# Layer 0 of a graph network: one scatter per row of edges instead of one per item

### What is the reference?

```python
rows, cols = (A_indices[0], A_indices[1])
gathered = x[cols] * A_values[:, None]
h = jax.ops.segment_sum(gathered, rows, num_segments=m)
h = jnp.einsum('md,od->mo', h, W)
mean = jnp.mean(h, axis=0)
var = jnp.var(h, axis=0)
h = (h - mean) * jax.lax.rsqrt(var + BN_EPS) * gamma + beta
return jax.nn.relu(h)
```

### Which lines change?

Items of one row are now added in a ring of 64 row slots (`z_rows`), at slot row modulo 64, and each row is scattered once. The vector engine's eviction becomes an add of PSUM onto the slot, whose number comes from a register; the index column of the slot is written for each item. ScalarE clears a slot for each item number, once the scatter of 64 rows before has landed in it. A row's scatter waits until 50 items from the row's own number on are out (`r + NB + 1`), whichever items the row has in fact.

```diff
@@ -52,7 +52,7 @@
 QUADS = ITEMS // 4
 ROWS4 = (ROWS + 3) // 4
 LAST4 = ROWS - 4 * (ROWS4 - 1)
-RING1, RING3 = 128, 64
+RING0, RING1, RING3 = 64, 128, 64
 KEEP = (NBT * (D + L3W) - RING3 * L3W) // D
 KEEP2, BACK2 = 6, (6, 16, 32, NBT)
 NODE_BATCH = (4, 4, 2, 4)
@@ -101,7 +101,7 @@
         blk_row = sb("blk_row", [1, LEAD + META], I32)
         row_row = sb("row_row", [1, LEAD + META], I32)
         G = sb("G", [P, RING, 256])
-        idx = sb("idx", [P, RING], I32)
+        idx = sb("idx", [P, RING0], I32)
         oh = sb("oh", [P, RING, 128])
         ident, ones, iota = sb("ident", [P, P]), sb("ones", [P, P]), sb("iota", [P, P])
         ones_b = sb("ones_b", [P, P], BF16)
@@ -179,7 +179,7 @@
         src_b = G[:, :, 0:P].bitcast(I32)
         same = msg[:, :, 0:P]
         scaled = pre_s[:, :, 0:P]
-        z_out = view(1024, [RING, P])
+        z_rows = big[:, 8192:8192 + RING0 * P].rearrange("p (r f) -> p r f", f=P)
 
         setup_at = [16000]
 
@@ -242,7 +242,7 @@
         scattered = [sem(f"scattered{k}") for k in range(COPIES)]
         x_back = attr_in[13:16]
         sums_in, SUMS_BEFORE = attr_in[8:13], 16 * (ITEMS // RING)
-        EDGE = [Phase("l0", "idx_ready oh_ready t_done ev_done row_done w_done same_ready dup_done spare_done sum_done out_ready"),
+        EDGE = [Phase("l0", "idx_ready oh_ready t_done ev_done row_done w_done same_ready dup_done spare_done sum_done out_ready slot_clear"),
                 Phase("l1", "oh_ready agg_done acc_done t_done ev_done e_done e_ready"),
                 Phase("l2", "oh_ready t_done ev_done eg_done pre_done add_done sil_done gate_done "
                             "t2_done ev2_done m_done msg_done agg_done acc_done"),
@@ -713,20 +713,20 @@
             barrier(pool)
             ph = EDGE[0]
 
-            def scatter(turn, k, i, uses):
-
-                if k % GROUP == 0:
-                    held(pool, ph["idx_ready"], uses[0])
-                held(pool, ph["out_ready"], i + 1)
-                held(pool, scattered[k % COPIES], uses[1])
+            def scatter(r, k, free):
+
+                held(pool, ph["out_ready"], ITEMS if isinstance(r, int) and r == ROWS - 1 else upto(r + NB + 1, ITEMS))
+                held(pool, scattered[k % COPIES], free)
                 pool.indirect_dma_start(sums[k % COPIES], bass.IndirectOffsetOnAxis(ap=idx[:, k:k + 1], axis=0),
-                                        z_out[:, k, :], None, compute_op=ALU.add).then_inc(scattered[k % COPIES], 16)
-            with pool.Fori(0, ITEMS // RING) as turn:
-                for k in range(RING):
-                    scatter(turn, k, turn * RING + k,
-                            (turn * 2 + k // GROUP + 1, turn * (16 * RING // COPIES) + 16 * (k // COPIES + 1)))
+                                        z_rows[:, k, :], None, compute_op=ALU.add).then_inc(scattered[k % COPIES], 16)
+            whole = ROWS // RING0 * RING0
+            with pool.Fori(0, whole - RING0 + 1, RING0) as turn:
+                for k in range(RING0):
+                    scatter(turn + k, k, turn * (16 // COPIES) + 16 * (k // COPIES + 1))
+            for r in range(whole, ROWS):
+                scatter(r, r - whole, 16 * (r // COPIES + 1))
             for k in range(COPIES):
-                pool.wait_ge(scattered[k], 16 * (ITEMS // COPIES + 1))
+                pool.wait_ge(scattered[k], 16 * ((ROWS - k + COPIES - 1) // COPIES + 1))
             barrier(pool)
             for c in range(5):
                 z = big[:, NBT * 128 + c * 1280:NBT * 128 + (c + 1) * 1280].rearrange("p (b f) -> p b f", f=128)
@@ -1137,7 +1137,18 @@
                             act.wait_ge(ph["sum_done"], n - 4 - 3)
                         a.activation(scaled[:, s % 4, :], bank[2 + s % 2][:, 0:P], ACT.Copy,
                                      scale=w_it[:, bass.ds(n - 4, 1)]).then_inc(ph["w_done"], 1)
-                edge_steps(act, 4, lambda turn: None, body)
+                    if live(0):
+
+                        if live(RING0):
+                            act.wait_ge(scattered[k % COPIES], turn * (16 // COPIES) + 16 * (k // COPIES + 2 - RING0 // COPIES))
+                        a.activation(z_rows[:, k % RING0, :], iota[:], ACT.Copy, scale=0.0).then_inc(ph["slot_clear"], 1)
+                for k in range(RING0):
+                    body(k, k, 0, lambda lag: k >= lag)
+                with act.Fori(RING0, ITEMS - RING0 + 1, RING0) as turn:
+                    for k in range(RING0):
+                        body(turn + k, k, turn, lambda lag: True)
+                for k in range(4):
+                    body(ITEMS + k, k, ITEMS, lambda lag: k < lag)
                 barrier(act)
 
             def edges2():
@@ -1514,6 +1525,10 @@
 
                 link(v.tensor_scalar(to_spare[:], src_it[:], -1.0, iota_p[:, 0:1], ALU.mult, ALU.add))
                 link(v.tensor_scalar(to_spare[:], to_spare[:], float(NBT * P), None, ALU.add))
+                regs = [dve.alloc_register(f"zrow{k}") for k in range(RING)]
+
+                def top(turn):
+                    dve.load(regs, row_row[0:1, bass.ds(turn + (LEAD - 6), RING)])
 
                 def body(n, k, turn, live):
                     if live(0):
@@ -1531,11 +1546,16 @@
                                         ALU.is_equal).then_inc(ph["same_ready"], 1)
                     if live(6):
                         s = (k - 6) % RING
+                        slot = dve.snap(regs[k], min_val=0, max_val=ROWS - 1) % RING0
+                        dve.wait_ge(ph["slot_clear"], n - 6 + 1)
+                        dve.wait_ge(ph["spare_done"], n - 6 + 1)
+                        v.tensor_tensor(idx[:, bass.ds(slot, 1)], spare[:, s:s + 1], src_it[:, bass.ds(n - 6, 1)],
+                                        ALU.add).then_inc(ph["idx_ready"], 1)
                         dve.wait_ge(ph["sum_done"], n - 6 + 1)
-                        if live(6 + RING):
-
-                            dve.wait_ge(scattered[s % COPIES], turn * (16 // COPIES) + 16 * ((k - 6) // COPIES - 1))
-                        v.tensor_copy(z_out[:, s, :], bank[4 + s % 2][:, 0:P]).then_inc(ph["out_ready"], 1)
+                        dve.wait_ge(ph["idx_ready"], n - 6 + 1)
+                        if not (isinstance(n, int) and n == 6):
+                            dve.wait_ge(ph["out_ready"], n - 6)
+                        v.tensor_tensor(at(z_rows, slot), bank[4 + s % 2][:, 0:P], at(z_rows, slot), ALU.add).then_inc(ph["out_ready"], 1)
                     if live(1):
                         s = (k - 1) % RING
                         dve.wait_ge(ph["same_ready"], n - 1 + 1)
@@ -1549,19 +1569,7 @@
                         v.scalar_tensor_tensor(out=spare[:, s:s + 1], in0=dup[:, s:s + 1], scalar=0.0,
                                                in1=to_spare[:, bass.ds(n - 2, 1)], op0=ALU.is_gt,
                                                op1=ALU.mult).then_inc(ph["spare_done"], 1)
-                    if k % GROUP == 1 and (not isinstance(n, int) or 1 < n <= ITEMS + 1):
-
-
-                        h = ((k - 1) // GROUP - 1) % 2
-                        cols = slice(h * GROUP, (h + 1) * GROUP)
-                        if not isinstance(n, int) or n > RING:
-
-                            for c in range(COPIES):
-                                dve.wait_ge(scattered[c], n * (16 // COPIES) - (16 // COPIES) * 13)
-                        dve.wait_ge(ph["spare_done"], n - 1)
-                        v.tensor_tensor(idx[:, cols], spare[:, cols], src_it[:, bass.ds(n - GROUP - 1, GROUP)],
-                                        ALU.add).then_inc(ph["idx_ready"], 1)
-                edge_steps(dve, 6, lambda turn: None, body)
+                edge_steps(dve, 6, top, body)
                 barrier(dve)
 
             def edges2():
```

### What did one profiled run look like?

One profiled execution on the slowest core, in us unless ns is written; L12 is line 12 of the kernel. 1 busy time (PEld: TensorE's weight loads), 2 busy tenths in 40 slices (PEclk: granted clock), 3 DMA queues, 4 the chain that ended last, 5 costly groups with the idle time before them and its releaser, 6 DMA issues. The chain is left out here.

```text
span 5325.2 us, 110376 instructions
## 1 busy us (share of the span) xinstructions
PE 4151.9 (78%) x21433; PEld 3144.2 (59%) x21434; DVE 3457.7 (65%) x11120; ACT 1880.3 (35%) x5420; POOL 3746.1 (70%) x3284
## 2 busy tenths in 40 slices
PE   2888888888884477777777899989998678878887
PEld 2666666666663355555555677777777556555556
DVE  6656656556563633333334788888887688888886
ACT  2322222222221222222222434434443455555553
POOL 1788888888885377777772377777776277777772
PEclk9655555555555776677778999999999888888889
DMA  5666665565566255555554466666665232323232
GB/s 171 104 90 92 90 88 93 88 93 88 93 89 123 67 181 179 183 178 181 175 181 148 147 202 198 194 197 198 198 197 171 78 57 56 56 56 57 56 56 58
DMA packets 789714, 666.80 MB, mean 125 GB/s; under 512 B 409613, under 2 KB 678892, under 8 KB 787475
## 3 DMA queue, kind: packets, MB, share of 16 engines
q0 software_dynamic: 211152, 281.46, 26.2%
q1 hardware_dynamic: 575478, 380.15, 25.2%
q10 hardware_dynamic: 2812, 2.00, 0.1%
HBM read 463.96 MB, written 230.86 MB: 130 GB/s over the span
## 5 line engine op out<-in xcount | busy, mean ns | idle before, releaser
L722 POOL DMA_INDIRECT sums<-work,idx x832 | 1288.5, 1549 | 324.0 <-issue 178.0
L1491 DVE TENSOR_TENSOR x_and_big<-psum,x_and_big 128x129 f32 (+2 forms) x2496 | 828.5, 332 | 720.7 <-PE psum L856 496.1
L754 POOL DMA_INDIRECT G<-table,src_it x832 | 859.9, 1034 | 324.9 <-issue 253.2
L754 POOL DMA_INDIRECT G<-table,work x782 | 770.4, 985 | 268.7 <-issue 235.9
L754 POOL DMA_INDIRECT x_and_big<-table,work x782 | 760.5, 973 | 273.8 <-issue 227.4
L891 PE MATMUL psum<-work 128*128 128x128 f32 x1664 | 625.1, 478 | 196.1 <-DVE work L1538 169.0
L1138 ACT ACTIVATE work<-psum,work 128x128 f32<-128x128 f32 x832 | 305.8, 368 | 1070.3 <-PE psum L883 1070.1
L891 PEld LDWEIGHTS psum<-work 128*128 128x128 f32 x1664 | 409.2, 305 | 385.5 <-DVE work L1538 381.7
L985 PE MATMUL psum<-x_and_big,oh 128*128 x1664 | 520.6, 468 | 122.7 <-DVE x_and_big L1678 110.5
L883 PE MATMUL psum<-x_and_big,work 128*128 x1664 | 585.7, 454 | 0.1
L1530 DVE TENSOR_SCALAR work<-G,src_it 128x128 f32<-128x128 int32 x832 | 274.6, 330 | 390.5 <-PE psum L891 383.9
(11 more groups left out here) (240 smaller groups left out, 7468.0 us busy)
## 6 DMA issues: line engine op xcount, KB each, us to landing
e_pre<-work SPq DMA_DIRECT2D x208, 512.0 KB
work<-e_pre SPq DMA_DIRECT2D x208, 512.0 KB
G<-e_meta SPq DMA_DIRECT2D x832, 64.0 KB, 3.1
work<-e_a SPq DMA_DIRECT2D x832, 32.0 KB
e_a<-in_edge_attr_dram SPq DMA_DIRECT2D x51, 488.0 KB
sums<-work,idx POOLq DMA_INDIRECT x832
G<-table,src_it POOLq DMA_INDIRECT x832
sums<-x_and_big POOLq DMA_DIRECT2D x4, 3264.0 KB
```

The costliest lines, as they stand in the source:

```text
L722: pool.indirect_dma_start(sums[k % COPIES], bass.IndirectOffsetOnAxis(ap=idx[:, k:k + 1], axis=0), z_out[:, k, :], None, compute_op=ALU.ad ...
L754: pool.indirect_dma_start(to, None, tab, bass.IndirectOffsetOnAxis(ap=of[:, n:n + 1], axis=0)).then_inc(quad_in[n // 4 % 4], 16)
L1491: v.tensor_tensor(to, ps, to, ALU.add).then_inc(EDGE[layer]["acc_done"], 1)
```

### How fast was the old version?

| | before |
|---|---|
| time, median of 3 runs | 5324.88 us (5322.28 to 5328.58) |
| profiled execution, its own time | 5326.85 us |
| its span | 5325.2 us |
| first and last scatter of layer 0 start | 141.8 and 1682.1 us |
| from 1000 to 1200 us: PE, DVE, ACT, POOL busy | 165.36, 119.53, 58.45, 167.07 us |
| from 1000 to 1200 us: granted TensorE clock, DMA share | 0.51, 0.60 |
| from 1800 to 1850 us: granted TensorE clock | 0.74 |

### Faster or slower?

The kernel now needs 6.4% more time.

The changed kernel took 5668.26 us (5663.27 to 5669.73), the kernel before 5326.48 us: ratio 1.064, 95% interval 1.0628 to 1.0651, 342 us more.

What follows compares the result with a forecast made beforehand. The vector engine's loop in layer 0, at 1.74 + 0.29 = 2.03 us per item against GpSimd's 1.85, was taken as the bound. So 832 x 2.03 = 1689 us replace 1542, 147 us more: 5470 us, range 5300 to 5545.

Steps and rivals of the forecast that it cites:

- the period was the whole price of the loop: Layer 0 item loop: 832 x 2.03 = 1689 us replace 1542, 147 us more.
- register work for the ring slot: Vector engine, layer 0, between comparison L1530 and eviction: counted per item within the 0.29 us added to the loop.
- which loop takes over: Layer 0: the vector engine's loop from one L891 to the next rises to 2.03 us, above GpSimd's 1.85.
- its terms: Layer 0 loop per item at the half clock: 1.74 us before plus 0.29 us added, 2.03 us.
- The 1.74 us: Layer 0, half clock: unhindered time from one third matmul (L891) to the next, before the change.
- The added part: Layer 0 loop: index write, its wait and register work, with a later-starting dependent add, 0.29 us in all per item.
- what takes no time: Layer 0: no clock rise expected, ScalarE's slot clear (some 0.3 us) has room, the add costs the copy's 0.29 us.
- The gain from 50 scatters fewer: Layer 0, GpSimd still the bound: 782 scatters for 832 save at most about 50 x (1.85 - 1.4) = 22 us.
- The rival that was named: Layer 0: full clock, loop 1.44 us, GpSimd stays the bound, about 5303 us; faster by over 0.2% had chance 0.17.

### Why was the prediction wrong?

**The main cause of the loss.** The vector engine's loop, which ran a little faster than GpSimd before, became the bound of layer 0. It lost in two ways: the index write of each item was put between the comparison and the add, which makes the period 2.04 us against the 1.85 us of a scatter, and the head of each turn of 16 items, where 16 registers are loaded, takes another 3.77 us. 832 x 2.04 + 51 x 3.77 = 1889 us stand against 832 x 1.853 = 1542 us (from the first scatter before to the end of the last): 347 us, and the 342 us that the change costs once the ends of the two stretches are counted (15 us before the first scatter on the one side, 4 and 6 us on the other). With the index write alone moved ahead of the comparison the kernel took 5317.88 us in one run, with the load started at a multiple of four words as well 5311.47 us, against 5325.66 us for the kernel before beside them. So the index write inside the loop decides: without it the slow load hides, though only just, as a turn of the vector engine then took 29.63 us against 29.65 us for 16 scatters.

**The step that failed: the period was the whole price of the loop.** The prediction gave 5470 us (5300 to 5545), and 5668.26 us were measured. It replaced 1542 us by 832 x 2.03 and left out the register load at the top of each turn, although the diff adds it. It names "register work for the ring slot" and prices only what goes with an item. The head of a turn measured 51 x 3.77 = 192 us, and 5470 us became 5668 us. The load took 3.79 us, where the same load of 16 registers takes 1.10 us in layer 1, since its first word is that of item - 6, which is no multiple of four. With the load started at item - 8, and 20 registers, it took 1.45 us, a turn 34.06 us instead of 36.41, and the kernel 5546.63 us. With no load at all, where the slot comes from the item number and items of one row are not added together, a turn took 32.33 us and the kernel 5458.45 us. That this is within 12 us of the 5470 forecast is partly luck: 0.81 us at the head of each turn stayed without the load (51 x 0.81 = 41 us, its cause open), and each item took 0.07 us less (58 us). The Trainium skill, "Runtime: NRT & Kernel Launch", section "Instruction fetch mechanics", puts a register load at about 200 ns for each register, on a page that speaks of loads from HBM, where the one here reads SBUF; by that figure 16 registers would be an estimated 3.2 us. The trace agrees roughly for a start that isn't at a multiple of four words (3.79 / 16 = 0.24 us), and differs for one that is (1.10 / 16 = 0.07 us); the measurement decides.

**Right: which loop takes over.** The prediction said that the loop from one third matmul through the comparison and the eviction to the next would rise above GpSimd's period, to 2.03 us. It measured 2.04 us, and GpSimd waited for the adds.

**Right by luck, as two errors cancel: its terms.** The 2.03 us were 1.74 us, the loop as read before, and 0.29 us for the index write, its wait and the register work. The 1.74 us, read from one item before, was not the bare loop: there the copy began 0.40 us after the comparison (1202.05 - 1201.65), and one item earlier, with the comparisons 1.53 us apart, 0.20 us after it:

```profile
1200.12 0.29 DVE L1530 TENSOR_SCALAR work<-G,src_it 128x128 f32<-128x128 int32 x1 [0.53 <-PE psum L891]
1200.32 0.28 DVE L1538 COPY work<-psum 128x128 f32<-128x128 f32 x1
...
1201.65 0.33 DVE L1530 TENSOR_SCALAR work<-G,src_it 128x128 f32<-128x128 int32 x1 [0.57 <-PE psum L891]
```

The added part was not 0.29 us either. In the changed kernel the index write begins 0.32 us after the comparison, and the add 0.37 us after the index write, though the write itself lasts 0.16: from comparison to add it is 0.69 instead of 0.20 us, 0.49 us more. 1.53 + 0.49 = 2.02. Moving the index write out took the period to 1.60 us, so it alone was worth 0.44 us and the add's own register work about 0.05.

**Right: what takes no time.** The clock stayed at the lower level, 1.2 GHz (granted 0.50 from 400 to 2000 us), with TensorE waiting in each item. ScalarE's clear of a slot (0.30 us) had no wait before it. The add lasts as long as the copy, 0.29 us. The gain from 50 scatters fewer was put at up to 22 us if GpSimd stays the bound, with 1.4 us for each of the first 50 items, for which it shows no row. With the index write moved and the load shortened it was 14 us, 10 of them at the start of the last scatter (1671.8 against 1682.1 us). The first scatter started at 220.4 us, 78.6 us later than before, which is 1.57 us an item.

**The rival that was named did not come.** A full clock would have brought the loop under GpSimd's period; the granted clock stayed at 0.50. A shorter loop did bring a gain (5311.47 us, where this rival said 5303), but by another way, the order of the instructions.

### What carries over to other kernels?

Where two engines run near the same period, draw the loop of the second one edge by edge, and put work that waits for nothing new ahead of the instruction that waits, not behind it: the same index write cost 0.44 us per item behind the comparison and nothing that the period shows ahead of it. Price the head of each turn apart from the items, register loads included, and compare the sum of a whole turn with the bound's. The stall of 4.25 us per turn was nearly free here once the turn as a whole, 29.63 us, fitted into the 29.65 us of 16 scatters and rows stood ready in the ring.

### What did the runs show of the hardware?

- A load of registers from SBUF depends on where its first word lies. From a multiple of four words 16 registers took 1.10 us (0.98 us on SyncE in layer 0) and 20 took 1.45 us; from elsewhere 16 took 3.79 us, 17 took 3.83 us and 18 took 4.29 us at the least. Worked out, that is 0.28 to 0.29 us for each four registers against 0.23 to 0.24 us for each one. Tried were starts at item - 6 and item - 29, on the vector engine and TensorE; only at item - 6 on the vector engine was the number of registers a multiple of four too. A quick start is no promise: SyncE's load of 16 registers from a multiple of four words in layer 1 had a median of 1.88 us. As with the 5.06 us that TensorE's 18 registers mostly took, the cause is open.
- A small write that the next instruction depends on costs far more than it lasts: with a [128, 1] index write of 0.16 us and register work ahead of it, the add began 0.49 us later behind the comparison, and 0.44 us of that went when the write was moved.
